# Fused attention and Mamba layers: V by head parity, B and C replicated by DMA, paired products on POOL, softplus without a cap

### What is the reference?

```python
# x: (128, 64, 256). Layer 0: attention within each sequence of 64, 16 heads of 16.
v = ((xn @ v_w + v_b) * src_mask[:, :, None]).reshape(B, T, H, -1)
y = einsum('bnmh,bmhl->bnhl', softmax(att), v)
x = x + silu(layer_norm(y, ...) * (1 + scale) + shift) @ out_w + out_b
# Layer 1: Mamba, DI = 512 channels, N = 16 states, 64 steps of time.
dt_r, B, C = split(einsum('bsd,ed->bse', u, x_proj_w), [64, 80], axis=-1)
dt = softplus(einsum('bsr,dr->bsd', dt_r, dt_proj_w) + dt_proj_b)
def step(h, (dt_t, B_t, C_t, u_t)):
    h = h * exp(dt_t[:, :, None] * A) + (dt_t * u_t)[:, :, None] * B_t[:, None, :]
    y = einsum('bdn,bn->bd', h, C_t)
```

### What was edited?

- V: weights, bias and PSUM layout are sorted by even and odd heads; each of two half-partition matmuls computes only the heads it needs (128 columns instead of 256), in two banks instead of four. DVE takes it with four operations of 512 columns per 64 partitions instead of eight of 256.
- B and C: the rows go to DRAM (`bc_rows`) and come back replicated, by four DMAs for B and four for C per tile. The eight matmuls and eight ACT copies per tile go.
- Products: POOL's B products take two units in one instruction (32 per tile instead of 64). The C products take two units in one: POOL the first pair of every quad, DVE the second. Before, POOL had one unit of 12 of the 16 quads and DVE the other 52.
- `dt*u` goes from DVE to POOL, which gives up the addition of `out_b` (now a matmul).
- Softplus is max(x, 0) + ln(1 + exp(-|x|)), with the bias in the matmul; the DVE operation that capped x goes and an ACT absolute value comes.
- Replicated chunks are loaded by blocks, each with its own semaphore; partitions are ordered channel by state. Places in the tables move.

```diff
-V_AT = (61, 61, 63, 63)
+V_AT = (60, 61)
-POOL_C = (0, 1, 2, 3, 4, 7, 9, 10, 11, 12, 13, 15)
+DTU_AFTER = (11, 11, 13, 13)
...
+                for q in blocks:
+                    for w in range(2):
+                        sp.dma_start(rep4[:, c % 2, w, q], src[w, q].unsqueeze(1).broadcast_to([SD, SG, TOK])).then_inc(rep_ready[c % 2][q], 16)
...
+            def load_rows(dst, tile, first, there):
+                rows = bc_rows[bass.ds(tile, 1), first:first + SG].rearrange("o n t -> (o n) t")
+                sp.dma_start(dst, rows.unsqueeze(0).broadcast_to([SD, SG, TOK])).then_inc(there, 16)
...
             def times_b(...):   # POOL
-                    pool.wait_ge(scanned, i * UNITS + (k + 1 - BU_RING))
-                nc.gpsimd.tensor_tensor(bu[:, k % BU_RING], rep4[:, c % 2, 1, q], b_rep[:, g], ALU.mult).then_inc(bu_ready, 1)
+                    pool.wait_ge(scanned, i * UNITS + (k + 2 - BU_RING))
+                slots = bu[:, k % BU_RING:k % BU_RING + 2]
+                nc.gpsimd.tensor_tensor(slots, rep4[:, c % 2, 1, q:q + 2], b_rep[:, g].unsqueeze(1).broadcast_to([P, 2, TOK]), ALU.mult).then_inc(bu_ready, 1)
...
             def times_c(...):   # POOL, units 0 and 1 of a quad
-                pool.wait_ge(scanned, i * UNITS + (k + 1))
-                nc.gpsimd.tensor_tensor(slot, slot, c_rep[:, n % NG], ALU.mult).then_inc(pool_ch, 1)
+                pool.wait_ge(scanned, i * UNITS + (n * QD + 2))
+                slots = hp[:, n * QD % HP_RING:n * QD % HP_RING + 2]
+                nc.gpsimd.tensor_tensor(slots, slots, c_rep[:, n % NG].unsqueeze(1).broadcast_to([P, 2, TOK]), ALU.mult).then_inc(pool_ch, 1)
+            def times_step(j, products, m):
+                products.taken(pool, f"DT{m}")
+                pool.wait_ge(u_ready, j * IC + (m + 1))
+                nc.gpsimd.tensor_tensor(stage[:, m % 2, 1], stage[:, m % 2, 0], u2[:, m], ALU.mult).then_inc(dtu_ready, 1)
...
             def softplus(...):   # ACT
-                act.wait_ge(cap_ready, j * IC + (m + 1))
-                nc.scalar.activation(pre[:, m % 2], pre[:, m % 2], ACT.Exp).then_inc(sp_exp, 1)
+                nc.scalar.activation(pre[:, m % 2], products.bank(f"DT{m}"), ACT.Abs).then_inc(sp_abs, 1)
+                act.wait_ge(sp_abs, j * IC + (m + 1))
+                nc.scalar.activation(pre[:, m % 2], pre[:, m % 2], ACT.Exp, scale=-1.0).then_inc(sp_exp, 1)
...
-            def cap(products, m):   # DVE
-                v.tensor_scalar(pre[:, m % 2], products.bank(f"DT{m}"), dt_b[:, m:m + 1], SP_CAP, ALU.add, ALU.min).then_inc(cap_ready, 1)
...
             def step_size(...):   # DVE
-                v.tensor_tensor(stage[:, m % 2, 1], stage[:, m % 2, 0], u2[:, m], ALU.mult).then_inc(dtu_ready, 1)
...
             def times_c(...):   # DVE, units 2 and 3 of a quad, after the scan of the next quad's first unit
-                v.tensor_tensor(slot, slot, c_rep[:, k // QD % NG], ALU.mult).then_inc(ch_ready, 1)
+                v.tensor_tensor(slots, slots, c_rep[:, n % NG].unsqueeze(1).broadcast_to([P, 2, TOK]), ALU.mult).then_inc(ch_ready, 1)
...
             def sum_states(i, n):   # PE
-                if n in POOL_C:
-                    pe.wait_ge(pool_ch, i * len(POOL_C) + pool_c(n * QD + QD))
+                pe.wait_ge(pool_ch, i * QUADS + (n + 1))
...
-            def spread(products, name, g):
-                t.matmul(products.bank(name)[:], sel_bc[:, g], xd[:], start=True, stop=True).then_inc(group_ready, 1)
```

More of the change, by code:

```diff
@@ L225, in build @@
         pre_ready, u_ready = sem("pre_ready"), sem("u_ready")
-        cap_ready, sp_exp, sp_ready, dtu_ready = sem("cap_ready"), sem("sp_exp"), sem("sp_ready"), sem("dtu_ready")
+        sp_abs, sp_exp, sp_ready, dtu_ready = sem("sp_abs"), sem("sp_exp"), sem("sp_ready"), sem("dtu_ready")
         stage_sent = [sem("stage_sent0"), sem("stage_sent1")]
-        rep_ready = [sem("rep_ready0"), sem("rep_ready1")]
+        rep_ready = [[sem(f"rep_ready{half}{q}") for q in range(QD)] for half in range(2)]
+        bc_saved, b_there, c_there = sem("bc_saved"), [sem(f"b_there{g}") for g in range(NG)], [sem(f"c_there{g}") for g in range(NG)]
         da_ready, bu_ready = sem("da_ready"), sem("bu_ready")
@@ L328, in store_chunk, with load_chunk, save_bc, load_b @@
                 sp.dma_start(staged[bass.ds(tile, 1), c].rearrange("o w p t -> p (o w) t"), stage[:, c % 2]).then_inc(stage_sent[c % 2], 16)
[L330 to L335, removed]
+            def load_chunk(c, tile, blocks=range(QD)):
+                src = staged[bass.ds(tile, 1), c].rearrange("o w (q d) t -> (o w) q d t", q=QD)
+                for q in blocks:
+                    for w in range(2):
+                        sp.dma_start(rep4[:, c % 2, w, q], src[w, q].unsqueeze(1).broadcast_to([SD, SG, TOK])).then_inc(rep_ready[c % 2][q], 16)
+            def save_bc(tile):
+                sp.dma_start(bc_rows[bass.ds(tile, 1)].rearrange("o n t -> (o n) t"), xd[R:R + 2 * NS]).then_inc(bc_saved, 16)
+            def load_rows(dst, tile, first, there):
+                rows = bc_rows[bass.ds(tile, 1), first:first + SG].rearrange("o n t -> (o n) t")
+                sp.dma_start(dst, rows.unsqueeze(0).broadcast_to([SD, SG, TOK])).then_inc(there, 16)
+            def load_b(g, tile):
+                load_rows(b_rep[:, g], tile, SG * g, b_there[g])
+            def load_c(g, tile):
+                load_rows(c_rep[:, g], tile, NS + SG * g, c_there[g])
             load_residual(0)
@@ L354, in body @@
                 out_row, row, mid_row, next_row, first_row, first_sub = (known((i + k) * w) for k, w in ((-1, TOK), (0, TOK), (1, TOK), (2, TOK), (3, TOK), (3, SUB)))
-                next_seq, masks, saved = known((i + 2) * NB), known(i + 3), known(i * 16 + 32)
+                next_seq, masks, saved, quads_done = known((i + 2) * NB), known(i + 3), known(i * 16 + 32), known(i * QUADS)
                 this_tile, next_tile = known(i * 1), known(i + 1)
-                chunk_there = [known(i * IC + (IC + c + 1)) for c in range(IC)]
-                chunks_sent = known(i * 32 + 64)
+                dtu_there = [known(i * IC + (IC + c + 1)) for c in range(IC)]
+                bc_there = known(i * 16 + 32)
+                b_used = [known(i * (UNITS // 2) + 26 + 2 * g) for g in range(NG)]
+                c_used = [known(i * QUADS + 13 + g) for g in range(NG)]
                 if work.ahead:
@@ L363, in body @@
                     x1_there = known(work.front.taken_count("O1"))
+                    xd_there = known(work.tr.taken_count("XD"))
                 if work.ahead:
@@ L377, in body @@
                     load_chunk(1, this_tile)
+                    if work.tail:
+                        sp.wait_ge(ch_ready, quads_done)
+                        sp.wait_ge(pool_ch, quads_done)
+                        load_c(NG - 1, this_tile)
                 if work.tail:
@@ L397, in body @@
                     load_residual(next_row)
[L398 to L401, removed]
                 if work.scan:
@@ L405, in body @@
                 if work.middle:
-                    for c in range(2, IC):
-                        sp.wait_ge(dtu_ready, chunk_there[c])
+                    sp.wait_ge(t_emptied, xd_there)
+                    save_bc(next_tile)
+                    for c in range(3):
+                        sp.wait_ge(dtu_ready, dtu_there[c])
                         store_chunk(c, next_tile)
@@ L411, in body @@
                     else:
-                        sp.wait_ge(stage_sent[0], chunks_sent)
-                    load_chunk(0, next_tile)
+                        sp.wait_ge(stage_sent[0], 16)
+                    load_chunk(0, next_tile, (0, 1))
+                    sp.wait_ge(bc_saved, bc_there)
+                    load_chunk(0, next_tile, (2, 3))
+                    sp.wait_ge(dtu_ready, dtu_there[3])
+                    store_chunk(3, next_tile)
+                    for g in range(NG):
+                        if work.scan:
+                            sp.wait_ge(bu_ready, b_used[g])
+                        load_b(g, next_tile)
+                        if not work.scan:
+                            load_c(g, next_tile)
+                        elif g < NG - 1:
+                            sp.wait_ge(ch_ready, c_used[g])
+                            sp.wait_ge(pool_ch, c_used[g])
+                            load_c(g, next_tile)
             run(sp.Fori, body)
@@ L420, in _, with times_b @@
             pool.wait_ge(loaded, LOADS)
[L422 to L434, removed]
+            def times_b(i, n, half):
+                c, g, q, k = n // NG, n % NG, 2 * half, n * QD + 2 * half
+                if g == 0:
+                    for own in (q, q + 1):
+                        pool.wait_ge(rep_ready[c % 2][own], i * 64 + (c // 2 + 1) * 32)
+                if c == 0 and half == 0:
+                    pool.wait_ge(b_there[g], i * 16 + 16)
@@ L448, in body @@
+            def times_step(j, products, m):
```

(102 more changed lines are left out.)

102 lines of the change are left out of this document (44 added, 58 removed), and 5 rows, old and new, of the table BEHIND.

### What did one profiled run look like?

One profiled execution on the slowest core, in us unless ns is written; L12 is line 12 of the kernel. 1 busy time (PEld: TensorE's weight loads), 2 busy tenths in 40 slices (PEclk: granted clock), 3 DMA queues, 4 the chain that ended last, 5 costly groups with the idle time before them and its releaser, 6 DMA issues.

```text
span 3165.1 us, 38458 instructions
## 1 busy us (share of the span) xinstructions
PE 2257.0 (71%) x10760; PEld 1013.2 (32%) x10760; DVE 2652.6 (84%) x3676; ACT 1601.0 (51%) x2836; POOL 1906.2 (60%) x1284
## 2 busy tenths in 40 slices
PE   3887686867868676686777768676786868766454
PEld 2443232333323333242333324233332333322121
DVE  2348979899797989979798897989989798998988
ACT  1456455455545546455554645555455554645432
POOL 0006666666656666655666666666665666667687
PEclk8888787877878778797877878887787877777765
DMA  4032222423313242323323322242331324233331
GB/s 125 8 95 53 63 51 68 107 60 86 80 47 73 60 107 67 80 59 70 77 60 86 87 62 51 69 105 60 86 80 47 73 60 105 62 80 80 79 74 33
DMA packets 167163, 227.63 MB, mean 72 GB/s; under 512 B 31264, under 2 KB 83520, under 8 KB 167040
## 3 DMA queue, kind: packets, MB, share of 16 engines
q1 hardware_dynamic: 167040, 226.41, 29.8%
HBM read 175.37 MB, written 50.99 MB: 72 GB/s over the span
## 4 chain that ended last, share of the span: by engine, by line
DVE 35%; PE 22%; issue 18%; POOL 11%; ACT 6%; DMA 4%; SPq 3%; DVEq 1%; ACTq 0%; POOLq 0%
DVE hp L837 15%; POOL bu L437 8%; DVE hp L846 6%; PE front L970 5%; DMA rep<-staged 4%; PE acc L1076 4%; PE front L1061 3%; DVE pre L804 3%; DVE u L813 2%; PE yb L1087 2%; PE front L983 2%; POOL hp L446 2%; ACT da L592 2%; SPq L335 2%; DVE stats L740 1%
## 5 line engine op out<-in xcount | busy, mean ns | idle before, releaser
L437 POOL TENSOR_TENSOR bu<-rep,b_rep 128x512 f32<-128x512 f32 x1024 | 1582.2, 1553 | 1055.0 <-DVE hp L837 781.4
L837 DVE TENSOR_TENSOR_SCAN hp<-da,bu 128x512 f32<-128x512 f32 x1024 | 1235.2, 1211 | 187.5 <-ACT da L592 165.7
L592 ACT ACTIVATE da<-rep,a_col 128x504 f32<-128x504 f32 x1024 | 695.5, 684 | 574.9 <-DVE hp L837 496.7
L1076 PE MATMUL acc<-hp,sel_red 128*32 128x512 f32 x2048 | 410.5, 886 | 379.9 <-DVE hp L846 379.8
L846 DVE TENSOR_TENSOR hp<-hp,c_rep 128x512 f32<-128x512 f32 x832 | 603.4, 726 | 0.4
L970 PE MATMUL front<-xm,w_in 128*128 128x512 f32 x512 | 312.7, 743 | 67.1 <-DVE prob L771 46.9
L998 PE MATMUL front<-mask_bias,sel_b 128*128 128x512 f32 x256 | 196.7, 860 | 164.0 <-DVE pre L804 94.0
L446 POOL TENSOR_TENSOR hp<-hp,c_rep 128x512 f32<-128x512 f32 x192 | 270.9, 1411 | 10.9 <-DVE hp L837 10.8
L1076 PEld LDWEIGHTS acc<-hp,sel_red 128*32 128x32 f32 x2048 | 47.6, 128 | 565.0 <-DVE hp L846 316.5
L1002 PEld LDWEIGHTS front<-kk,qh 32*64 32x64 f32 x2048 | 151.5, 172 | 140.3 <-issue 140.3
L1002 PE MATMUL front<-kk,qh 32*64 32x128 f32 x2048 | 192.7, 344 | 0.0
(11 more groups left out here) (111 smaller groups left out, 3156.4 us busy)
## 6 DMA issues: line engine op xcount, KB each, us to landing
rep<-staged SPq DMA_DIRECT2D x512, 256.0 KB, 6.6
staged<-stage SPq DMA_DIRECT2D x64, 512.0 KB, 2.9
xt<-in_x SPq DMA_DIRECT2D x16, 512.0 KB, 3.8
gate<-gate_rows SPq DMA_DIRECT2D x32, 256.0 KB, 4.0
xz<-in_x SPq DMA_DIRECT2D x16, 512.0 KB
x_rows<-xt SPq DMA_DIRECT2D x16, 512.0 KB, 4.8
x_keep<-x_rows SPq DMA_DIRECT2D x16, 512.0 KB, 4.6
out_x<-gate SPq DMA_DIRECT2D x16, 512.0 KB, 3.2
```

The source lines that it names most:

```text
L437: nc.gpsimd.tensor_tensor(bu[:, k % BU_RING], rep4[:, c % 2, 1, q], b_rep[:, g], ALU.mult).then_inc(bu_ready, 1)
L592: nc.scalar.activation(seqs(da[k % 2][:])[:, :, 1:T], seqs(rep4[:, c % 2, 0, q])[:, :, 1:T], ACT.Exp, scale=a_col[:, u:u + 1]).then_inc(da ...
L837: v.tensor_tensor_scan(hp[:, k % HP_RING], da[k % 2][:], bu[:, k % BU_RING], 0.0, ALU.mult, ALU.add).then_inc(scanned, 1)
L1076: ins = t.matmul(acc[SD * q:SD * q + SD], sel_red[:], hp[:, (n * QD + q) % HP_RING], start=False, stop=(n % NG == NG - 1), tile_position=( ...
```

### How fast was the old version?

| | before |
|---|---|
| time, median of 3 (lowest to highest) | 3167.08 us (3166.49 to 3167.22) |
| span of the profiled execution | 3165.1 us |
| DVE busy | 2652.6 us (84%) |
| PE busy | 2257.0 us (71%) |
| POOL busy | 1906.2 us (60%) |
| ACT busy | 1601.0 us (51%) |
| DMA, share of 16 engines (queue q1) | 29.8%, 226.41 MB |
| chain that ended last | DVE 35%, PE 22%, issue 18%, POOL 11%, ACT 6%, DMA 4% |

### Did it help?

The kernel now needs 5.0% more time.

The kernel became slower: 3326.7 us, median of 4 (3324.22 to 3329.86), against 3167.15 us; ratio 1.0497, interval 1.0482 to 1.0512.

What follows compares the result with a forecast made beforehand. The prediction took DVE to bound the loop: some 139 us of work plus about 25 idle make a tile about 164 us, 24 less. Fifteen tiles save 360 us, giving 2805 us, range 2680 to 2940.

Steps and rivals of the forecast that it cites:

- DVE bounds the loop: Steady tile of 188 us: DVE busy 164.8 us, POOL 119.6, ACT 100.0; DVE's work falls to some 139 us.
- the idle time at about 25 us a tile: DVE's idle time per tile: of 23 us about 25 stay, fewer waits for V and da, more for POOL.
- a pair takes 1.25 us: DVE's C products: 52 singles cost 37.3 us a tile, sixteen pairs would cost 20 us, saving 17 us.
- dt\*u, caps and V: Other work leaving DVE, per tile: four dt*u save 5 us, four caps 3 us, V about 1 us.
- A POOL pair takes 2.1 to 2.5 us: POOL's paired products: 256 more columns add an estimated 0.34 to 0.47 us, from 1076 ns for 256.
- POOL needs about 122 us a tile: POOL's work per tile: B pairs 80 us, C pairs 34 to 37, dt*u 6; fits under DVE.
- POOL will limit some quads: Quads without side work: DVE needs about 6 us and POOL 7.3 us, so DVE waits for POOL there.
- The strongest way to slower: POOL in the loop: pairs save nothing, contention makes POOL need 191 us a tile, about 3220 us; slower overall 0.04.
- milder form: POOL in the loop: 3.1 us a pair puts POOL at 150 us and the time near 2900 us; no own chance.

### Why was the prediction wrong?

**Main cause.** The pairing of the products made the kernel slower. With both products back in single units it took 3083.9 us, 243 us less than the changed kernel's 3326.7 and 2.7% less than the kernel before (3168.5 us in that comparison). That kernel kept the rest of the change (V by head parity, B and C by DMA, `dt*u` on POOL, softplus without a cap, the moved places), so these together are not what made it slower. Its C products also had their old share (DVE 52 of 64 units instead of 32), and POOL's stood behind the first B product of the next quad again, not behind all of them. The 243 us are for all of this together. Two effects are in it; their gains overlap and do not add up:

1. *Long POOL instructions in DVE's way.* A product on DVE with both inputs in SBUF waited until the POOL instruction in flight ended; among the C products of all kernels one record is otherwise. POOL's B product begins when a scan releases it; a single one lasts 1.25 to 1.27 us undisturbed, about one scan (1.21), and is nearly over when DVE comes to its C product. A pair lasts 2.35 us. B alone back to single saved 153 us beside C pairs (3326.7 to 3174.1), and 283 us beside single C products (3366.7 to 3083.9), where DVE's product fell from 1086 to 751 ns. With its second operand in PSUM (a stale `da` in place of C) DVE's pair took 1182 to 1198 ns every time, instead of 2209 on average, and the time fell by 173 us to 3153.3 us; the whole slowdown was 160.
2. *C pairs, with their new share, give back as waiting what they save as work.* With B single, they took 179 us from DVE's busy time and added 270 us of idling, and the kernel took 3174.1 instead of 3083.9 us; the scan's wait for ScalarE's `da` went from 264 to 398 us. Which of the pairs, the share and POOL's place does this was not tested apart. Part of this runs through the sums: PE stood 453.8 us for POOL's C pair in the changed kernel, and its transposes, which ScalarE copies out between two `da`, stand behind. When PE no longer waited for POOL's product the time fell by 80 us, although the scan then waited 41 us longer for `bu`. When POOL made its C pair one B pair earlier the time fell by 149 us, so the place alone weighs much; DVE's busy time fell by 69 us in it, so this does not part the two effects.

The traces say what ScalarE did while the scan waited for `da`. In the changed kernel it stood for PE's transposes in about 112 of these 450.7 us; with all products single in about 55 of 264. For nearly all the rest it was working, and about 240 us (against 136) of that was on other instructions than the `da`. So the late sums are the smaller part. That three scans in a row leave ScalarE no product on DVE to do its other work behind would explain the larger one; no kernel tested that. A kernel with the PSUM operand and no wait for POOL's product together was not run.

TensorE's granted clock had a mean of 0.78 before, 0.75 in the changed kernel and 0.77 with all products single. The last kernel was the fastest at a clock below that of before, so the lower clock by itself does not explain the slowdown; what it adds in the changed kernel is open.

**Point by point.** The prediction summed a tile to about 164 us, 139 of DVE's work and 25 of its idle time. It took 200, about 159 and 41.

- *DVE bounds the loop, so less work on DVE shortens it.* Less work there was (2652.6 to 2520.3 us), but at 84% busy the other 16% were not fixed. This is one of the two steps that failed: the sum kept the idle time at about 25 us a tile, and it was some 41 us (200 less 159).
- *"If 512 more columns add about 0.53 us, a pair takes 1.25 us, 20 us in all: 17 us saved."* The other failed step: 15 of the 20 us by which DVE's work was put too low. Undisturbed the pair does take 1.2 us; in the kernel it took 2209 ns, 35 us a tile against 37 before. The trace before already held the warning. Of two DVE multiplications of the same shape with both operands in SBUF, the C product took 718 ns and the one of `dt*u` 1234 ns, a difference that the prediction priced and did not ask about. The C product's own largest value there was 1777 ns against a median of 664 in the whole span.
- *dt\*u, caps and V save 9 us a tile.* In the whole span the removed groups and the shorter V were 77.4, 47.3 and 54.0 less 43.9 us, 135 us or 8.4 a tile. With the products single, DVE's busy time fell by 104 us and the time by about 84. So the work was sized well, and somewhat over half of what it was to bring in time came.
- *A POOL pair takes 2.1 to 2.5 us, POOL needs about 122 us a tile.* Right for the B pair (2413 ns); the 80 us for 32 of them is the upper end of that range, not its middle. The C pair took 2794 ns, because it in turn waited for DVE. POOL was busy 127 to 128 us in 200, and idled 1043 us for the scan: never full in the loop.
- *POOL will limit some quads.* True and small: the scan's wait for `bu` rose from 21 to 63 us in the whole run.
- *The strongest way to slower was POOL as a bottleneck at 3.9 us a pair.* The direction of that rival came true by another route. Contention stretched DVE's C pair by about 1.0 us on average and POOL's only from some 2.35 to 2.79, where the rival needed 3.9. The prediction had no rival in which DVE's was stretched. Its milder form, 3.1 us a pair, adds up to 155 us of POOL and not 150.

### What carries over to other kernels?

Merging a helper's instructions lengthens the time for which it can hold up another engine. Here a POOL product of twice the size saved an estimated 0.17 us and lasted 2.35 us instead of 1.25, and DVE's products with both operands in SBUF waited for what was left of it. On a pair of engines that hand work to each other, keep the helper's instructions no longer than the step that releases them, or give the critical engine's product an operand in PSUM, before merging anything. The first was faster here (3083.9 us); the second was tried only with a stale operand (3153.3 us), and what filling a PSUM bank with C costs was not measured. Where two instructions of the same shape have different means in a trace, look at minimum, median and maximum first: the gap here was waiting, and it grew with what was merged. And price a removed piece of work with the idle time it was hiding: here 179 us less work on DVE came with 270 us more waiting.

### What did the hardware show?

- A DVE product with two SBUF operands and a POOL product excluded each other for whole instructions, and either could be the loser: in the changed kernel DVE's C pair took 1197 to 3211 ns and POOL's 2332 to 3344. In one record, in the kernel with most C pairs on a PSUM operand, a DVE product with both operands in SBUF took 6787 ns: it waited through three POOL instructions that followed each other without a gap. The scan (PSUM and SBUF) was 1187 to 1225 ns, and the product with a PSUM operand 1182 to 1198 ns, beside the same POOL work.
- POOL's multiplication of 1024 columns took 2.33 us at least and of 512 columns 1.25, so its fixed cost is an estimated 0.17 us (twice 1.25 less 2.33). A pair saved little on POOL. The single B products took 1628 ns in the median in the kernel before, and 1269 with B single beside C pairs on DVE, each at least 1252: most of the difference is then waiting for DVE and not the cost of a start.
- With the replicating loads by blocks, the DMA queue moved more bytes in a smaller share of engine time: 260.5 MB at 23.7% of a span of 3328.2 us, against 226.4 MB at 29.8% of 3165.1. A load of 256 KB into `rep4` landed in 4.1 us in the median instead of 6.6.
